# Unread products in TensorE's pauses of a last attention tile, and a projection whose last head is copied block by block

## The edit

The last head of the output projection signals a new semaphore, `cond_summed`, after each of its four column blocks, in place of `head_done` once at its end; VectorE and ScalarE wait before each copy for the block that it reads. In own-block attention TensorE runs products whose result nothing reads (into bank 0, 512 columns each) ahead of the last tile's `turn_probs` (28), `attend` (2), `output` (3) and `turn_um` (6); the first of them waits for the last `clipped`, with which bank 0 is free.

```diff
-    cond_copied = sem("cond_copied")
+    cond_copied, cond_summed = sem("cond_copied"), sem("cond_summed")
...
                                                        stop=last and weights is wo_low)
-                ins.then_inc(head_done, 1)
+                    if last:
+                        ins.then_inc(cond_summed, 1)
+                if not last:
+                    ins.then_inc(head_done, 1)
...
-            dve.wait_ge(head_done, HQ)
             for n in range(1, KT * HT, 2):
+                dve.wait_ge(cond_summed, n // HT + 1)
                 link(nc.vector.tensor_copy(m.cond_t[:, n // HT, (n % HT) * 512:(n % HT) * 512 + 512], bank(m, n)))
...
-            act.wait_ge(head_done, HQ)
             for n in range(0, KT * HT, 2):
+                act.wait_ge(cond_summed, n // HT + 1)
                 nc.scalar.activation(m.cond_t[:, n // HT, (n % HT) * 512:(n % HT) * 512 + 512], bank(m, n), ACT.Copy).then_inc(cond_copied, 1)
...
+            def idle_products(count):
+
+                for i in range(count):
+                    nc.tensor.matmul(bank(m, QKV), exact(ct_high[:, 0:P]), exact(wqk_high[:, 0, 0, :]), start=True, stop=True)
...
+            pe.wait_ge(clipped, 3 * TILES + LEAD)
+            idle_products(28)
             turn_probs(TILES - 1)
+            idle_products(2)
             attend(TILES - 1)
+            idle_products(3)
             output(TILES - 1)
+            idle_products(6)
             turn_um(TILES - 1)
```

## The program it belongs to

```python
def cond(x, ...):                       # 32 query heads, 8 key heads, 512 paged keys + 32 own
    ...
    o = einsum('bhqk,bkhd->bqhd', probs, v_all).reshape(bsz, seqlen, HQ * D)
    return einsum('bse,de->bsd', o, Wo)             # output projection: 4096 -> 512

def attn(hidden_states, w_qkv, ...):    # 32 heads of 16, within each sequence of 32
    q, k, v = split(clip(einsum('bsd,ed->bse', hidden_states, w_qkv), -8, 8), 3)
    q, k = layer_norm(q, ...), layer_norm(k, ...)
    scores = einsum('bqhd,bkhd->bhqk', q, k) * scale + alibi, causal
    attn = einsum('bhqk,bkhd->bqhd', softmax(scores), v).reshape(B, S, D)
    return einsum('bsd,ed->bse', attn, w_out)

x = x + attn(cond(x, ...), ...)
x = x + ffn(cond2(x, ...), ...)         # cond2: a convolution along the sequence
```

## Where the time went without the edit

| | us |
|---|---|
| time, median of 3 runs | 1448.34 (1448.17 to 1449.66) |
| the profiled execution's own time | 1449.27 |
| its span in the trace | 1447.5 |
| PE busy | 1368.3 (95%) |
| DVE busy | 955.1 (66%) |
| ACT busy | 819.8 (57%) |
| POOL busy | 754.5 (52%) |
| mean granted TensorE clock, share of full | 0.984 |

### Profiler output for the unedited kernel

The page is one execution under the profiler, slowest core; times in us unless marked ns, Lnnn a source line. Parts: engine busy times, 40 slices in busy tenths (PEclk is TensorE's granted clock), DMA queues, the critical chain, the costliest instruction groups (busy, mean ns, idle before and its releaser), DMA issues. The chain is left out here.

```text
span 1447.5 us, 30485 instructions
## 1 busy us (share of the span) xinstructions
PE 1368.3 (95%) x8272; PEld 1116.3 (77%) x8272; DVE 955.1 (66%) x2588; ACT 819.8 (57%) x2122; POOL 754.5 (52%) x970
## 2 busy tenths in 40 slices
PE   7999999989999999999999999998989988999698
PEld 6878888868888888888878788887868865666496
DVE  4678878857666766676766676676960027888427
ACT  4689999866556655665655566655322325445312
POOL 1277777884555555555555565654756631212022
PEclk9999999989999999999999999999999999999899
DMA  7543434356787788888888888882111150000441
GB/s 225 146 146 109 138 112 116 123 149 198 229 249 226 239 241 246 236 246 234 244 232 234 241 236 246 237 245 63 45 44 44 51 196 3 0 0 0 131 153 58
DMA packets 246425, 228.39 MB, mean 158 GB/s; under 512 B 29200, under 2 KB 209584, under 8 KB 244592
## 3 DMA queue, kind: packets, MB, share of 16 engines
q1 hardware_dynamic: 216080, 134.70, 32.0%
q0 software_dynamic: 30304, 93.20, 21.4%
HBM read 200.44 MB, written 27.34 MB: 157 GB/s over the span
## 5 line engine op out<-in xcount | busy, mean ns | idle before, releaser
L249 POOL DMA_INDIRECT gathered_values<-in_v,idx_now x256 | 260.7, 1018 | 115.2 <-issue 60.2
L860 DVE CUSTOM_DVE_ANT_0 wk<-psum,wk 128x544 f32<-128x544 f32 x256 | 185.4, 724 | 187.9 <-PE psum L772 180.6
L891 ACT ACTIVATE wk<-psum 128x512 f32<-128x512 f32 x256 | 152.9, 597 | 242.8 <-PE psum L778 241.6
L792 PE MATMUL psum<-wk,gathered_values 128*128 128x128 f32 x2048 | 271.2, 275 | 3.5 <-DMA gathered_values<-v_dram 2.3
L792 PEld LDWEIGHTS psum<-wk,gathered_values 128*128 128x128 f32 x2048 | 248.8, 192 | 5.2 <-DMA gathered_values<-v_dram 3.4
L414 POOL TENSOR_SCALAR roped<-raw,wk 128x128 f32<-128x128 f32 x320 | 192.3, 618 | 96.7 <-DVE raw L596 96.4
L885 ACT ACTIVATE wk<-wk,small 128x544 f32<-128x544 f32 x256 | 191.7, 749 | 28.3 <-DVE small L864 4.1
L771 PE MATMUL psum<-gathered_keys,qb 128*128 128x288 f32 x512 | 172.0, 418 | 17.2 <-DMA gathered_keys<-in_kT 12.4
L628 PE MATMUL psum<-w_high,x_high 128*128 128x512 f32 x384 | 157.7, 411 | 9.1 <-DVE w_low L537 9.1
L778 PE MATMUL psum<-ident,wk 128*128 128x128 f32 x1024 | 154.3, 273 | 0.6 <-DVE wk L840 0.6
L772 PE MATMUL psum<-gathered_keys,qb 128*128 128x256 f32 x512 | 153.2, 381 | 0.0
(11 more groups left out here) (253 smaller groups left out, 2558.4 us busy)
## 6 DMA issues: line engine op xcount, KB each, us to landing
gathered_keys<-in_kT SPq DMA_DIRECT2D x1024, 64.0 KB
q_dram<-stage_q SPq DMA_DIRECT2D x64, 256.0 KB, 2.3
qb<-q_dram POOLq DMA_DIRECT2D x64, 256.0 KB
gathered_values<-in_w SPq DMA_DIRECT2D x11, 1024.0 KB, 5.7
wo_raw<-in_wo SPq DMA_DIRECT2D x32, 256.0 KB, 2.7
big<-lag_dram SPq DMA_DIRECT2D x32, 256.0 KB, 5.2
v_dram<-stage_v SPq DMA_DIRECT2D x64, 64.0 KB, 1.8
k_dram<-stage_q SPq DMA_DIRECT2D x16, 256.0 KB, 2.5
```

The source lines that it names most:

```text
L249: pool.indirect_dma_start(out=value_block(m, half, k), out_offset=None, in_=t["v"].rearrange("a g k n -> (a g k) n"), in_offset=bass.Indir ...
L792: ins = nc.tensor.matmul(out_bank(j // HALF)[:, r * P:(r + 1) * P], value_block(m, slot, k)[:, r * D:(r + 1) * D], probs_t[:, j % 2, k * P ...
L860: nc.vector.tensor_tensor_reduce(out=masked[:, j % 2, :], in0=scores_bank(j), in1=mask[:, j // HK, :], scale=1.0, scalar=-3.0e38, op0=ALU. ...
L891: nc.scalar.activation(probs_t[:, j % 2, :], turned_bank(), ACT.Copy).then_inc(p_copied, 1)
```

## Expected

It took two places where one engine waits for another with nothing else to do as the bound. 1448.34 less 2.2 us (copies) and 4.35 us (last tile's clock) gave 1441.8 us, range 1439.8 to 1444.3.

## Timing with the edit

New time over old: 0.9952, so close to no change.

The changed kernel took 1442.74 us (median of 7 runs, 1438.34 to 1444.63), against 1448.34 us (1446.02 to 1451.6, 7 runs) before. The ratio over all these runs is 0.9952, with a 95% interval of 0.9936 to 0.9967: 7.0 us less, 4.8 to 9.3. The two medians lie 5.6 us apart, which is within that interval.

A forecast was written before the change was run, and what follows sets the result against it.

The forecast's parts named there:

- The copies: 2.2 us: Output projection to own-block attention: copies of three of four column blocks fit under the products, one remains; 2.2 us less.
- Little beyond that from the shorter pause there: Same change of stage: TensorE's pause shrinks with the copies; 2.2 us counted in full, and little beyond it.
- The 28 products fit in the pause, and the small ones cost nothing: Last own-block attention tile: 28 products take 6.2 us in a pause of over 7; three and six should delay nothing.
- The 28 hold the clock: Last own-block attention tile: unread products avert the fall to 1.2 GHz; attend 2.06 instead of 3.63 us, output 3.60 instead of 6.03.
- The tail gains 4.35 us: Last own-block attention tile: attend gains 1.6 us, output 2.4, transposes some 0.8, less 0.45 for two unread products; all count.
- The convolution ran at the full clock already and gains nothing: Convolution, behind own-block attention: already at the full clock, so no gain counted.
- The way to the other side: Last tile: clock not kept up, eleven products at half rate add some 2.8 us; ends at 1449 us; no separate chance.

## Looking back

### Why the prediction was right in its sum, and where two steps missed

The main cause of the measured gain of 7.0 us (4.8 to 9.3, ratio 0.9952) is TensorE's granted clock: with the unread products it stayed at 2.4 GHz from the last tile's softmax through the convolution; without them it fell to 1.2 GHz in the tile's pause and stayed there for 6.8 to 17.1 us. The granted clock of whole executions says the same: it was 0.985 to 0.990 in all 19 runs with all the unread products (7 with the copies changed too, 12 without), and 0.977 to 0.984 in 23 runs of the kernel before and 12 with the copies changed alone. The second cause is the copies. Run apart, the unread products alone gave a ratio of 0.9974 (0.9959 to 0.9990), and the copies alone 0.9989 (0.9973 to 1.0005). From the traces, the four without unread products spent on average 89.3 us in the last tile's tail (from the softmax's end to the last transposes) and in the stretch from the convolution's first product to the end (87.8 to 92.5); the two with all 39 (28, 2, 3 and 6 ahead of the tile's four steps) spent 83.9: 5.4 us less. The copies add 2.2 us, so the traces make it 7.5 us, within the interval. Below, the tail is that first stretch, and a spell is a stretch at 1.2 GHz.

- **The copies: 2.2 us, because three of four column blocks are copied under the products.** Right. From the last product to the end of the copies it took 2.98 us before and 0.80 after, and all that follows moved by it: the stretch from there to the last softmax's end was 172.03 and 172.08 us. The copies' share rests on the traces: the runs with the copies changed alone allow 2.2 us, and also none.
- **Little beyond that from the shorter pause there.** Right in size. The pause shrank from 4.72 to 2.58 us, yet the first 16 products behind it took 8.80 us in both traces, as the clock fell after the change too, at 1181.6, when TensorE had been at work again for 1.3 us. That pair was not typical: in five of seven traces with the shorter pause these products took 7.1 us, at the full clock, and in none of the four with the longer. The clock then fell later in the stage, and up to the last softmax's end the seven took 0.5 us less on average, within their scatter.
- **The 28 products fit in the pause, and the small ones cost nothing.** Right. The 28 took 6.62 us, against 6.2 in the sum, and ended 0.95 us before the transposes. The tail was 9.57 us with the eleven small ones (2, 3 and 6) and 9.51 without.
- **The 28 hold the clock.** Right. In all six traces that had them the last tile ran at the full clock (tail 9.50 to 9.57 us). In all five that lacked them the clock fell inside the pause, at the latest 4.6 us after TensorE's last work ahead of it; one of these five had the eleven small ones.
- **The tail gains 4.35 us.** This is the first term that was mis-sized. It compared two tiles of one trace, and that execution's lower spell had lasted 13.7 us, over attend (3.63 us) and most of the output products (6.03). Profiled again, the same kernel had a spell of 6.8 us once (attend 2.80, output 3.70, tail 10.71) and of 17 us once (tail 14.27). With the copies changed alone the tail was 10.69. These four traces without unread products average 12.4 us, so the gain is 2.8 us on average and anything from 1.1 to 4.7 in one execution.
- **The convolution ran at the full clock already and gains nothing.** This failed as a step, for the same reason: it was true of the one trace read. In the two other traces of the same kernel a spell of 3.4 or 6.8 us lay at the convolution's start. From the convolution's first product to the end the four traces without unread products took 76.9 us on average, the two with all of them 74.4: 2.5 us that the sum lacked. Of these, some 1.5 us lie in the convolution (32.5 us on average to the feed-forward stage's first product, against 31.0), and some 1.1 us in the feed-forward stage, where the lower spell at its start took 6.8 us in the four and 3.4 us in the two. In the traces this part goes with the small products and not with the 28: in the one trace with the eleven alone the stretch took 74.4 us, and with the 28 alone 76.8 and 75.0. The two errors, 1.5 us too much and 2.5 too little, nearly cancelled, and so 6.55 us came close to 7.0. That was luck.
- **The way to the other side: if the clock is not kept up, eleven products at half rate add 2.8 us.** This did not come about with the whole change. With the 28 left out the clock did fall, and it cost 0.3 us, not 2.8 (tail 10.99 against 10.69 and 10.71 at spells of the same 6.8 us), since the spell was over before the output products. Only the first two of the eleven ran at half rate.

That the same pause costs a different time in each execution has a counterpart in the Trainium skill, "TensorE: Matmul & The Clock Gate", section "What's actually happening": the number of slow matmuls of one kernel differs from run to run, 6, 11 or 14 in its example, there at the kernel's start. The traces agree, for a pause in the middle of a kernel: the output products behind the same 7.3 us pause took 3.70, 6.03 and 6.43 us.

What stays open: whether the six products behind the output products avert the spell in the convolution (none of four traces with them had one, five of seven without them had one), or whether that is chance in part. As open is why the spell at the start of the feed-forward stage was 3.4 us in the three traces with all eleven small products and 6.8 us in the eight others: in the three the clock also fell later against the stage's first product (within 0.1 us of it, against 0.6 to 2.2 us ahead of it).

### What to carry to other kernels

Before a gain from TensorE's clock is put into a sum, the length of the lower spell has to be read from several traces of the same kernel: here it was 6.8, 13.7 and 17.1 us in three executions, and one trace over-rated one stretch and hid another. Unread products in a pause in which TensorE would wait in any case were close to free here (0.06 us for eleven of them, at the full clock); with the first two of them at 1.2 GHz the same eleven cost 0.3 us. A last round of sums that finishes its PSUM banks one after the other should signal each part as it is finished, so that the copies run under it.

### What the runs showed of the hardware that was not expected

The granted clock did not fall at a fixed time after TensorE's last product. In the five traces without the 28 products it fell 4.6, 4.0, 2.0, 4.0 and 3.6 us after the last transposes of the tile before. At the change from the output projection to own-block attention, with a pause of 2.6 us, it once fell 1.3 us after TensorE had begun again, once it fell 2.0 us after the last product, and in five other traces with the same pause it didn't fall there, but 16 to 22 us after the last product. It also did not rise at a fixed time after work had come back: in the longest spell TensorE was busy for 11.0 of 17.1 us at 1.2 GHz.

Executions of the same kernel differed by more than the change is worth: 23 runs of the kernel before on one chip lay between 1442.68 and 1455.86 us, and the output projection's last product alone ended anywhere from 1174.7 to 1182.9 us in eleven traces, whose products are the same up to there.
